# Turning the router's rows by transposing transfers instead of TensorE

## The edit

Rows are turned by four SBUF-to-SBUF transposing transfers a group on the sync queue, which waits for the group's low parts. TensorE's transposes, both copies and the f16 identity go. The router's products move from between the two tiles to behind the second tile's up products. Places and scatters of a group move one step on: two of its four tiles are scattered ahead of the next group's low parts and two behind, and the later tables are made one step on.

```diff
+            def turn_rows(n):
+                sp.wait_ge(low_ready, (n + 1) * G)
+                if not is_first(n):
+                    sp.wait_ge(logits_ready, 2 * n)
+                for t in range(G):
+                    sp.dma_start_transpose(rows_t[:, t // 2, t % 2, :, :, :].rearrange("p a c n -> p (a c) n"),
+                                           rows16[:, n % ROWS, t, 0:2 * D]).then_inc(rows_turned, 16)
             def step(n, par, kind):            # sync engine
+                if kind == "lead" and not is_first(n):
+                    turn_rows(n - 1)
                 if kind != "end":
                     sp.wait_ge(h1_done, (n + 1) * G)
...
                 if kind in ("tiles", "end"):
+                    turn_rows(n - 1)
                     for k in range(PER_STEP):
...
             def step(n, par, kind):            # GpSimd
                 if kind == "tiles":
+                    scatter(n - 2, par, [0, 1])
                     low_parts(n - 1, 1 - par)
-                    if is_first(n, LEAD + 2):
-                        scatter(n - 2, par)
-                    else:
+                    scatter(n - 2, par, [2, 3])
+                    if not is_first(n, LEAD + 2):
                         i, tile_par = early(n, par, 0)
                         add(i - 1, 1 - tile_par)
-                    scatter(n - 1, 1 - par, range(G) if n + 1 < NG else [0, 1])
                     add(*early(n, par, 0))
...
             def step(n, par, kind):            # VectorE, kind "tiles"
+                    places(n - 2, par)
...
-                    tile(*early(n, par, 0), before_y=lambda: take_rows(n - 1))
-                    route(n - 1, 1 - par)
+                    tile(*early(n, par, 0))
...
-                    tile(*early(n, par, 1), midway=lambda: places(n - 1, 1 - par))
+                    tile(*early(n, par, 1), before_y=lambda: route(n - 1, 1 - par))
...
             def router(n, half):               # TensorE
-                pe.wait_ge(rows_taken[half], n + 1)
                 if half == 0:
+                    pe.wait_ge(rows_turned, 16 * G * (n + 1))
...
-                        if t == 2 and is_first(n, LEAD + 2):
+                        if t == 2:
                             picks_before(n - 2, par)
...
-                    pe.wait_ge(hid_ready, a * HC + 2)
-                    finish(n - 1, 1 - par)
-                    tile(b, b_par, w, midway=lambda: picks_before(n - 1, 1 - par))
+                    tile(b, b_par, before_down=lambda: finish(n - 1))
```

More of the change, by code:

```diff
@@ L87, in build @@
     DOWN = (5, 7)
-    LEAD_TURN = (5, 6)
     TURN = 6
@@ L106, in build @@
         ident32 = sb("ident32", [P, P], F32)
-        ident16 = sb("ident16", [P, P], F16)
         before = sb("before", [P, P], BF16)
@@ L251, in build @@
         rows_turned = sem("rows_turned")
-        rows_taken = [sem(f"rows_taken{i}") for i in range(2)]
         logits_ready = sem("logits_ready")
@@ L300, in phase1_steps @@
                 step(n, n % 2, "tiles")
-                if n in COUNTED[1:]:
-                    recount(COUNTED.index(n))
+                if n - 1 in COUNTED[1:]:
+                    recount(COUNTED.index(n - 1))
             step(NG, NG % 2, "end")
@@ L307, in early, with tiles_after @@
             return (n - (LEAD + 1)) * PER_STEP + k, ((par - (LEAD + 1)) * PER_STEP + k) % 2
-        def tiles_after(engine, tile, after={}):
+        def tiles_after(engine, tile, after={}, first_tile=None):
             for i in range(INTERLEAVED, MID):
-                tile(i, i % 2)
+                if i == INTERLEAVED and first_tile is not None:
+                    first_tile(i, i % 2)
+                else:
+                    tile(i, i % 2)
                 if i in after:
@@ L328, in x_landed @@
             return (x_loaded[n], 16) if n < 4 else (x_loaded[par], 16 * ((n - par) // 2))
-        def turn_bank(n, half):
-            return bank[LEAD_TURN[half] if n < LEAD else half]
         def scattered_rows(engine, groups):
@@ L466, in _ @@
             nc.gpsimd.memset(ident32[:, :], 0.0)
-            nc.gpsimd.memset(ident16[:, :], 0.0)
             nc.gpsimd.memset(before[:, :], 1.0)
@@ L475, in _ @@
             steps.link(nc.gpsimd.memset(pad_rows[:, :, :], 0.0))
-            for ident in (ident32, ident16):
-                nc.gpsimd.affine_select(out=ident[:, :], in_=ident[:, :], compare_op=ALU.not_equal, fill=1.0,
-                                        base=0, pattern=[[-1, P]], channel_multiplier=1)
+            nc.gpsimd.affine_select(out=ident32[:, :], in_=ident32[:, :], compare_op=ALU.not_equal, fill=1.0,
+                                    base=0, pattern=[[-1, P]], channel_multiplier=1)
             nc.gpsimd.affine_select(out=before[:, :], in_=before[:, :], compare_op=ALU.is_gt, fill=0.0,
@@ L570, in step @@
                     add(*early(n - 1, 1 - par, 1))
+                    scatter(n - 2, par, [0, 1])
+                    add(*early(n, par, 0))
                     scatter(n - 2, par, [2, 3])
-                    add(*early(n, par, 0))
-                    scatter(n - 1, 1 - par, [0])
                     add(*early(n, par, 1))
@@ L587, in _ @@
             phase1_steps(step, lambda: stored(COUNTED[0]), lambda times: stored(COUNTED[times]))
-            last_rows = {INTERLEAVED + t - 1: lambda t=t: scatter(NG - 1, (NG - 1) % 2, [t]) for t in range(1, G)}
+            last_rows = {INTERLEAVED + t: lambda t=t: scatter(NG - 1, (NG - 1) % 2, [t]) for t in range(G)}
             tiles_after(pool, add, {**last_rows, MID - 1: lambda: stored(NG)})
@@ L648, in take_z @@
                 nc.scalar.copy(zt[:, t % 2, :], bank[t % 2][:, 0:D]).then_inc(zt_ready, 1)
[L650 to L657, removed]
             def normalise2(n, par, tiles=range(G)):
@@ L716, in lead_step @@
                 normalise2(n, par)
-                if not is_first(n):
-                    take_rows(n - 1, 0)
-                    take_rows(n - 1, 1)
                 high_parts(n, par)
@@ L852, in residual @@
                 stats_of(1, stats2_ready)
[L854 to L861, removed]
             def route(n, par):
@@ L1175, in step @@
                 if kind == "end":
-                    tile(*early(n, par, 0), before_y=lambda: take_rows(n - 1))
-                    route(n - 1, 1 - par)
-                    tile(*early(n, par, 1), midway=lambda: places(n - 1, 1 - par))
+                    tile(*early(n, par, 0), midway=lambda: places(n - 2, par))
+                    tile(*early(n, par, 1), before_y=lambda: route(n - 1, 1 - par))
                 elif kind == "tiles":
@@ L1187, in step @@
                         statistics1(n + 1, 1 - par)
+                    places(n - 2, par)
                     if first_of_kind:
-                        places(n - 2, par)
                         low_weights(6)
@@ L1207, in _, with first_alone @@
             late_table()
-            tiles_after(dve, tile, {INTERLEAVED: lambda: located(MID, NT, coef, first[:, 0:1])})
+            def first_alone(i, par):
+                tile(i, par, midway=lambda: places(NG - 1, (NG - 1) % 2))
+            tiles_after(dve, tile, {INTERLEAVED: lambda: located(MID, NT, coef, first[:, 0:1])}, first_alone)
             scale_y(NT - 1, (NT - 1) % 2)
@@ L1350, in down, with tile @@
                 mm.then_inc(down_ready, 1)
-            def tile(i, par, w=None, h1_taken=None, midway=lambda: None):
+            def tile(i, par, w=None, h1_taken=None, midway=lambda: None, before_down=lambda: None):
                 if is_last(i):
@@ L1379, in tile, with finish @@
                     mm.then_inc(up_ready, 1)
+                before_down()
                 if not is_first(i) and not is_last(i):
                     down(i - 1, 1 - par)
-            def finish(n, par):
-                turn_rows(n, par, 0)
-                turn_rows(n, par, 1)
+            def finish(n):
                 router(n, 0)
@@ L1406, in step @@
                     b, b_par = early(n, par, 1)
-                    tile(a, a_par)
-                    w = weights_of(b)
-                    pe.wait_ge(hid_ready, a * HC + 2)
-                    finish(n - 1, 1 - par)
-                    tile(b, b_par, w, midway=lambda: picks_before(n - 1, 1 - par))
-                    counts(NG, len(ENDS) + 1)
+                    tile(a, a_par, midway=lambda: picks_before(n - 2, par))
+                    tile(b, b_par, before_down=lambda: finish(n - 1))
                 elif kind == "tiles":
@@ L1454, in lead_step @@
                     z(n + 1, 1 - par, 1)
-                if not is_first(n):
-                    turn_rows(n - 1, 1 - par, 0)
-                    turn_rows(n - 1, 1 - par, 1)
                 if n < PAIRS:
@@ L1463, in lead_step @@
                         pe.wait_ge(tiles_ready, 1)
-                    router(n - 1, 0)
-                    router(n - 1, 1)
+                    finish(n - 1)
             z(0, 0, 0)
@@ L1469, in _, with last_places @@
```

(6 more changed lines are left out.)

## The computation

```python
x = x + (norm_adj @ (layernorm(x) @ weight) + bias)      # norm_adj: 128 x 128, one for all 64 graphs
xt = layernorm(x).reshape(-1, 256)
logits = xt @ Wg + bg                                     # 8 experts
top_vals, top_idx = top_k(logits, 2)
gate_w = zeros((8192, 8)).at[arange(8192)[:, None], top_idx].add(softmax(top_vals))
for e in range(8):                                        # W1, W3: 256 x 512, W2: 512 x 256
    y = y + gate_w[:, e:e+1] * ((silu(xt @ W1[e]) * (xt @ W3[e])) @ W2[e])
x = x + y
```

## The kernel as it stood

| what | value |
|---|---|
| median of three runs (lowest to highest) | 815.44 us (813.9 to 816.67) |
| the profiled execution's own time, its span | 815.97 us, 814.2 us |
| PE, DVE, ACT, POOL busy | 90%, 67%, 52%, 50% |
| transposes of rows (L1259), steps 6 on | 16 a group, 1.06 us |
| copies to `rows_t`: ACT L656, DVE L860 | 1005 ns, 692 ns (median) |
| `xt<-routed` transposing transfer of 256 rows: issue, landing | 1326 ns, 4.3 us (median) |
| `weights` transfer of 512 KB: landing | 9.4 us (median) |
| first expert product (L1375) | 131.61 us |

### Its profile

One profiled execution on the slowest core, in us unless ns is written; L12 is line 12 of the kernel. 1 busy time (PEld: TensorE's weight loads), 2 busy tenths in 40 slices (PEclk: granted clock), 3 DMA queues, 4 the chain that ended last, 5 costly groups with the idle time before them and its releaser, 6 DMA issues. The chain is left out here.

```text
span 814.2 us, 22754 instructions
## 1 busy us (share of the span) xinstructions
PE 733.3 (90%) x6608; PEld 634.0 (78%) x6609; DVE 545.6 (67%) x1932; ACT 421.9 (52%) x1007; POOL 410.7 (50%) x423
## 2 busy tenths in 40 slices
PE   4997554999999998999999999999999999999991
PEld 3776343788887877788788888888888888888881
DVE  4667797778777787778876666666666665656561
ACT  2766793566675766678434434344443434444330
POOL 2267342766686666666756434344343433334343
PEclk9998767899999999999999999999999999999996
DMA  8983242365554556454466664554545445453532
GB/s 261 372 317 113 73 132 72 110 130 126 146 138 95 132 120 137 93 108 94 88 127 126 118 89 64 73 69 66 78 59 72 65 66 72 59 79 57 74 48 31
DMA packets 149696, 88.56 MB, mean 109 GB/s; under 512 B 100209, under 2 KB 141298, under 8 KB 149618
## 3 DMA queue, kind: packets, MB, share of 16 engines
q1 hardware_dynamic: 122866, 51.08, 26.3%
q0 software_dynamic: 26752, 36.46, 25.4%
HBM read 21.89 MB, written 47.00 MB: 85 GB/s over the span
## 5 line engine op out<-in xcount | busy, mean ns | idle before, releaser
L1375 PE MATMUL bank<-xt,weights 128*128 128x256 f16 x3408 | 388.9, 274 | 9.9 <-DVE weights L961 9.9
L1375 PEld LDWEIGHTS bank<-xt,weights 128*128 x3408 | 333.4, 98 | 52.0 <-issue 10.8
L552 POOL DMA_INDIRECT out_dram<-y,target x142 | 222.7, 1569 | 272.8 <-DVE y L1105 234.0
L627 ACT ACTIVATE silu<-bank,silu_scale 128x256 f32<-128x256 f32 x284 | 134.0, 472 | 246.3 <-PE bank L1375 183.3
L1344 PE MATMUL bank<-weights,shared 128*128 x1704 | 197.9, 273 | 1.0 <-issue 0.5
L1082 DVE SCALAR_TENSOR_TENSOR shared<-bank,up_scale,silu 128x256 f32<-128x256 f32 x284 | 134.9, 483 | 88.6 <-ACT silu L627 85.7
L1344 PEld LDWEIGHTS bank<-weights,shared 128*128 128x128 f16 x1704 | 165.4, 98 | 23.7 <-issue 4.2
L533 POOL DMA_INDIRECT routed<-rows,slot_index x128 | 128.5, 1004 | 58.6 <-issue 58.0
L1068 DVE TENSOR_TENSOR shared<-shared 128x256 f16<-128x256 f32 x284 | 134.7, 475 | 12.9 <-ACT shared L617 2.7
L617 ACT CAST shared<-shared 128x256 f16<-128x256 f32 x284 | 113.0, 398 | 38.4 <-DVE shared L1082 38.0
L1245 PE MATMUL bank<-gw_sb,zt 128*128 128x256 f32 x256 | 81.0, 443 | 0.0
(11 more groups left out here) (149 smaller groups left out, 539.2 us busy)
## 6 DMA issues: line engine op xcount, KB each, us to landing
weights<-in_L_ffn_W_dram SPq DMA_DIRECT2D x24, 512.0 KB, 9.4
out_dram<-h SPq DMA_DIRECT2D x16, 512.0 KB, 3.4
xg<-in_x_dram SPq DMA_DIRECT2D x14, 512.0 KB, 5.3
out_dram<-y,target POOLq DMA_INDIRECT x142, 3.9
routed<-pad_rows SPq DMA_DIRECT2D x8, 264.0 KB
routed<-rows,slot_index POOLq DMA_INDIRECT x128
xt<-routed SPq DMA_TRANSPOSE x71
xr<-routed SPq DMA_DIRECT2D x71, 8.0 KB
```

What stands on the lines that cost most here:

```text
L552: pool.indirect_dma_start(out, bass.IndirectOffsetOnAxis(ap=target[:, par, c:c + 1], axis=0), y[:, par, c, :], None, compute_op=ALU.add).t ...
L627: nc.scalar.activation(silu[:, hc % 2, :], bank[hc][:, 0:TILE], ACT.Silu, scale=silu_scale[:, 0:1]).then_inc(silu_ready, 1)
L1375: mm = nc.tensor.matmul(bank[hc][:, side * TILE:(side + 1) * TILE], halves[:, bass.ds(w + ((2 * side + a) * PIECE + k * HID + hc * P), P)] ...
```

## Timing with the edit

The kernel now needs 7.4% more time.

The changed kernel takes 876.0 us (median of 4 runs, 874.12 to 878.18) where the kernel before took 815.22 us beside it: a ratio of 1.074, 95% interval 1.0709 to 1.0771. That is 60.8 us slower; 828 us with a range of 803 to 850 had been forecast. The profiled execution has a span of 874.6 us and a mean granted clock of 0.913 (0.956 before).

What follows compares the result with a forecast made beforehand. The prediction took TensorE to bound the kernel while tiles and groups interleave. It summed 815.4 us, plus 5 us for the interleaved steps, plus 8 us for the lead, to about 828 us, range 803 to 850.

Steps and rivals of the forecast that it cites:

- late rows: Interleaved steps: four transfers after the low parts bring rows near 305, while the second tile's up products end at 302.3.
- the sum's term for the interleaved steps: Eleven steps with tiles and groups interleaved: 25 us saved on TensorE is given back to waiting, with about 5 us lost.
- The forecast of 2 to 4 us a step: Interleaved steps, after the second tile's up products: TensorE would wait 2 to 4 us a step for the turned rows.
- 25 us saved, about 30 us waited: Interleaved steps: about 2.3 us saved in each of eleven steps, 25 us, against TensorE's waits for rows; about 5 us lost.
- the scatters ahead of the low parts: GpSimd in interleaved steps: two scatters put first move the end of the low parts from 296.5 to about 298.
- The lead: Stage before the interleaved steps: first transfer queues behind the last weights, rows arrive near 54, costing plus 8 us.
- the 7 us: Lead stage: about 7 us of the 15 us delay is made good by transposes and copies saved.
- What the change saved: TensorE in interleaved steps: turning and routing hold it 3.1 us; about 2.3 us goes from each of eleven, 25 us.

## Looking back

### Why the prediction was wrong

The forecast was 828 us and the kernel took 876.0. The direction and the mechanism seen first, late rows, were right; the loss was sized at a fifth. The step that failed is the sum's term for the interleaved steps, the ones in which a group runs beside two expert tiles, up to the first tile that runs alone: a loss of 5 us was forecast and 44.8 us were measured (276.6 us before, 321.4 with the change). The term left out the slower clock behind each wait and a second chain that the moved order makes.

**Main cause.** The change makes two new limits side by side in the interleaved steps, the wait for the turned rows and the chain behind the moved order, and a late start ahead of them. Both limits removed at once, in a kernel whose router reads the rows of the group before and whose GpSimd and VectorE order is put back, bring these steps from 321.4 back to 275.5 us and the kernel to 833.3 us, 43 us less than with the change. The wait for rows removed alone brings 10 us (866.0 us): VectorE still waits 47.8 us for GpSimd's adds there, and TensorE 31.2 us for what stands behind them. GpSimd's old order alone (low parts and the add of the tile before ahead of all scatters), the half of the other limit that was tried by itself with the transfers in place, brings 10 us too (865.8 us): VectorE's wait falls from 55.6 to 15.4 us, but 33.5 us of waits for rows remain.

- **Limit one: the rows come late.** The four transfers of a group start when GpSimd has finished the low parts, hold their queue for about 6 us and land about 2 us later. In the profile TensorE waits 40.9 us for them in eleven steps. The forecast of 2 to 4 us a step was close to its upper end: 3.7 us on average, against about 30 us in the sum.
- **What that step left out: the clock behind the wait.** After a wait of 2.9 to 4.9 us the 24 down products took 4.45 to 5.30 us instead of 2.78, 22.0 us in all, and the granted clock over one such stretch was 0.51, which is the lower of the two levels (1.2 and 2.4 GHz) nearly throughout. In the one step that waited 1.28 us they took 2.81 us. The Trainium skill, "TensorE: Matmul & The Clock Gate", section "What's actually happening", says that "the default state is throttled, and activity releases the throttle"; the trace agrees, by the 0.51 behind the wait of 4.24 us. How short a wait is harmless stays open: with GpSimd's old order, products behind a wait of 1.33 us took 4.25 us. So the sum "25 us saved, about 30 us waited" missed its third term.
- **Limit two: the moved order.** The prediction counted the scatters ahead of the low parts only as a delay of the rows, and said nothing of what else now stands behind them. GpSimd adds the tile before to the output behind the scatters; VectorE may not write the next tile's row numbers until that add has landed; and the route, the scaling of y and the residual stand behind that write in VectorE's order. The wait there was 2.1 us before the change and 55.6 us after it. With the low parts put ahead of all scatters, and each transfer waiting for its own rows alone, the rows came in time and the kernel was slower still, 902.0 us: TensorE waited 53.4 us for the picks that the route makes. With the rows turned by TensorE as before and only the order of the change kept, the kernel took 843.1 us: 28 us of loss without one transposed row transfer. GpSimd's old order took 8 us of these back, and VectorE's places (the slots of a group's rows in the experts' regions) moved from the head of the step to the middle of its first tile another 9.
- **The lead: mechanism right, size too small.** The first rows were forecast for 54 us, behind the last weights, and the router ran at 53.20. The forecast let 7 us of the delay be made good before the first expert product and so gave the lead 8 us. It started 13.8 us late, so that only 1.7 of the 15.5 us were made good; the prediction named no row for the 7 us. With the lead's rows turned by TensorE the kernel took 854.9 us, 21 us less than 876.0.
- **What the change saved was sized about right**: 3.1 us a step on TensorE became 1.1 us, 22 us in eleven steps against 25 forecast. They show in the kernel without both limits, which runs its interleaved steps as fast as before in spite of a 7.8 us wait for one tile, whose transfer stood behind the rows' four in the sync queue. What the copies taken off ScalarE and VectorE were worth was not measured by itself.

One way to split the 60.8 us, by kernels that add one thing at a time: the new order without transfers 843.1 us (28 us), transfers from group 5 on 854.9 us (12 us more), transfers in the lead too 876.0 us (21 us more). The split depends on the path: in the full change the two limits stand side by side, so nearly all of 63 us of waits and slow products at the router, removed alone, were worth 10 us.

The Trainium skill, "VectorE: DVE Perf Modes", section "Rules for kernel authors", advises for a 128 x 128 transpose to use TensorE if a PSUM destination will do, and the DMA crossbar otherwise. The router needs its rows in SBUF, so by that row the transfers would be the choice; the runs of this order of work went the other way, with 843.1 us for TensorE's transposes and the copies out of PSUM and 876.0 us for the transfers.

What stays open: the last 11 us of the order's 28, since the kernel that shows them turns rows on TensorE and waits 9.5 us for copies; the moved order undone as a whole with the wait for rows kept, which was not run; and a start of the lead's transfers ahead of the last weights, which was not tried.

### What to carry to other kernels

Before work is moved from a busy engine to a transfer, add up the time from the last input to the last landing (here 8 us for four transfers), look at what already stands in that queue, and give the consumer that much other work; here waits of 2.9 to 4.9 us on TensorE were paid a second time in the slower products behind them. When in-order work is moved later on one engine, follow what the engines behind it are waiting for, not only the data that the change is about: here an add behind scatters held up a copy, and the copy held up the route and the residual. The largest wait in a profile need not be the loss, as another chain may end just behind it: take away the wait alone, then both.

### What the runs showed that was not expected

- A transposing transfer of 128 rows between SBUF held its queue as long as one of 256 rows from DRAM: 1286 ns against 1326 ns in the median. Half the data did not halve the issue, so four of them took 5.1 to 6.4 us of the queue with no weights ahead. The two kinds also differ in where the rows lie, so that the number of rows alone does not matter is not shown.
- Removing all but 3.3 us of TensorE's largest new wait, 40.9 us, and with it most of 22 us of slow products moved the kernel by 10 us; putting the low parts first, which also all but ended that wait, made it 26 us slower than the change.
